# Last stage of a fused four-layer model: on GpSimd, the gather of a later expert is issued ahead of the scatter of an earlier one

## What was changed

On POOL, the loop is shifted by two experts. After the first three gathers the order is gather 3, gather 4, gather 5, scatter 0, gather 6, scatter 1, and so on to gather 15, scatter 10, and then scatters 11 to 15. Waits, buffers, transfers and the other engines' programs stay as they are.

```diff
                 for e in range(3):
                     gather(e)
-                for e in range(E):
-                    scatter(e)
+                for e in range(E + 2):
                     if e + 3 < E:
                         gather(e + 3)
+                    if e >= 2:
+                        scatter(e - 2)
                 for p in range(2):
                     pool.wait_ge(added[p], E // 2 * MOVED)
```

## The computation

```python
B, S, D, O, E = (8, 512, 256, 256, 16); K = 64
probs = jax.nn.softmax(einsum('bsd,de->bse', x, Wg) + bg, axis=-2)
vals, idx = jax.lax.top_k(jnp.transpose(probs, (0, 2, 1)), K)
tok = x[bidx, idx]
h = relu(einsum('bekd,edo->beko', tok, w1) + b1b)
h = relu(einsum('bekd,edo->beko', h, w2) + b2b)
h = einsum('bekd,edo->beko', h, w3) + b3b
outputs = zeros((B, S, O)).at[bidx, idx].add(h * vals[..., None])
```

## The kernel as it stood

| what | value |
|---|---|
| time before, median of 3 runs | 5554.3 us (5542.16 to 5558.44) |
| the profiled execution | 5548.52 us, span 5546.8 us |
| busy share of the span | PE 84%, PEld 71%, VectorE 44%, ScalarE 28%, POOL 11% |
| experts' block of L3, first transpose to the end of the span | 5190.73 to 5546.8 us |
| granted TensorE clock from 5250 to 5365 us, share of full speed | 0.80 |
| in that stretch of 115.00 us, busy | PE 68.24 us, POOL 52.04 us, VectorE 17.32 us, ScalarE 12.64 us |

### Its profile

The page is one execution under the profiler, slowest core; times in us unless marked ns, Lnnn a source line. Parts: engine busy times, 40 slices in busy tenths (PEclk is TensorE's granted clock), DMA queues, the critical chain, the costliest instruction groups (busy, mean ns, idle before and its releaser), DMA issues. The chain is left out here.

```text
span 5546.8 us, 203685 instructions
## 1 busy us (share of the span) xinstructions
PE 4668.2 (84%) x84710; PEld 3945.5 (71%) x84710; DVE 2446.6 (44%) x13761; ACT 1573.8 (28%) x9151; POOL 610.8 (11%) x597
## 2 busy tenths in 40 slices
PE   6775558999999999679999459965999999998655
PEld 5775137888888888568888336654999999997333
DVE  1113864455555555234444313325565565655211
ACT  2222222333333333222222001101444444444111
POOL 0000000121121201300100310013000000000244
PEclk6555565799999999869999779985555555555877
DMA  0000010243343434600000212212000000000333
GB/s 36 2 2 17 0 48 3 91 140 129 135 138 137 142 120 153 214 30 2 2 2 2 106 54 71 68 39 83 4 4 4 4 4 4 4 4 16 83 81 66
DMA packets 136913, 311.54 MB, mean 56 GB/s; under 512 B 17522, under 2 KB 104846, under 8 KB 120420
## 3 DMA queue, kind: packets, MB, share of 16 engines
q0 software_dynamic: 41856, 188.63, 10.7%
q1 hardware_dynamic: 89042, 104.96, 5.9%
q10 hardware_dynamic: 5138, 5.25, 0.3%
HBM read 238.61 MB, written 63.71 MB: 55 GB/s over the span
## 5 line engine op out<-in xcount | busy, mean ns | idle before, releaser
L319 PE MATMUL l_ifg<-l_lo,l_wp 128*128 128x8 f16 x12288 | 569.4, 169 | 3.1 <-DVE l_lo L414 3.0
L319 PE MATMUL l_ifg<-l_hi,l_wp 128*128 128x8 f16 x12288 | 559.9, 169 | 13.5 <-DVE l_hi L409 11.3
L319 PEld LDWEIGHTS l_ifg<-l_hi,l_wp 128*128 128x128 f16 x12288 | 451.1, 105 | 110.8 <-DVE l_hi L409 110.8
L319 PEld LDWEIGHTS l_ifg<-l_lo,l_wp 128*128 128x128 f16 x12288 | 462.4, 105 | 5.1 <-DVE l_lo L414 4.2
L363 ACT ACTIVATE l_s_if<-l_ifg 128x16 f32<-128x16 f32 x1024 | 187.4, 183 | 667.4 <-PE l_ifg L319 605.3
L1018 PE MATMUL l_ps_h<-l_rowsT,l_wbuf 128*128 128x128 f32 x1920 | 343.7, 298 | 24.2 <-issue 16.6
L398 DVE TENSOR_TENSOR l_fc<-l_s_if,l_cell 128x8 f32<-128x8 f32 x1024 | 171.4, 167 | 359.8 <-ACT l_s_if L363 358.3
L298 PE MATMUL l_ifg<-x_T,l_wx 128*128 128x128 f32 x768 | 293.9, 489 | 20.2 <-DVE l_wx L383 20.2
L1028 PE MATMUL l_ps_y<-l_wbuf,l_hid 128*128 128x256 f32 x960 | 298.1, 407 | 4.7 <-DVE l_y L1234 4.7
L1018 PEld LDWEIGHTS l_ps_h<-l_rowsT,l_wbuf 128*128 128x128 f32 x1920 | 271.1, 196 | 35.6 <-issue 20.9
L118 PE MATMUL l_pre<-l_hi,l_wp 128*128 128x8 f16 x4096 | 196.2, 171 | 105.8 <-ACT l_hi L211 105.8
(11 more groups left out here) (411 smaller groups left out, 11166.3 us busy)
## 6 DMA issues: line engine op xcount, KB each, us to landing
l2f_w<-in_L_ffn_W_dram SPq DMA_DIRECT2D x21, 1024.0 KB, 13.8
l_rows<-l_expert_in SPq DMA_DIRECT2D x120, 128.0 KB
l_expert_out<-l_y SPq DMA_DIRECT2D x120, 128.0 KB
l3f_w<-in_L_ffn_w_dram SPq DMA_DIRECT2D x48, 256.0 KB, 3.0
expert_in<-l2r_zeros SPq DMA_DIRECT2D x1, 5124.0 KB, 17.2
l2e_rows<-expert_in SPq DMA_DIRECT2D x7, 732.0 KB
expert_out<-l2e_y ACTq DMA_DIRECT2D x7, 732.0 KB
x_T<-in_xT_dram SPq DMA_DIRECT2D x1, 4096.0 KB, 12.9
```

Of the source, the lines that this page charges most:

```text
L319: last = nc.tensor.matmul(sums(p, g, m)[:, at:at + B], wp[:, part, k, cols(g, m)], state[j][:, k], start=False, stop=True, skip_group_chec ...
```

## Forecast, written ahead of the run

It took the experts' block as a loop through TensorE and POOL, with POOL's issues slower than TensorE afterwards. Waits of 116.9 us plus 25 us of clock make 142 us, less some 6 us: net about 136 us, 5418 us, range 5402 to 5440.

## On the chip

New time over old: 0.9754, so faster.

The changed kernel took 5417.1 us (median of 4 runs, 5413.15 to 5420.61), against 5556.4 us of the kernel before beside it: ratio 0.9754, 95% interval 0.9734 to 0.9773, 139 us less by the medians and 137 us by the ratio. The profiled execution spans 5418.3 us. Counted from the first transpose of the experts' block to the end of the span, the block took 5418.3 - 5198.96 = 219.3 us, before 5546.8 - 5190.73 = 356.1 us: the gain there is 136.7 us. The two profiled spans differ by only 128.5 us, because the stages before this block, which the change leaves alone, took 8.2 us longer in the execution profiled after; over the six profiled executions of this document the block starts between 5187.57 and 5198.96 us.

The account below looks back on a forecast made before the run.

Parts of the forecast that it names:

- 13 waits of TensorE: Experts' block: 13 of 14 gather waits, 116.9 us, go once gathers are issued right after the transposes freeing their buffer.
- The pauses also cost TensorE its clock: Transposes and third layer behind a pause run at the lower clock; some 2 us in each of 12 rounds return, 25 us.
- the forecast's 2 us a round: Experts' block: paused rounds less their pause last 14.3 or about 13.5 us, against 11.7 us unbroken; some 2 us come back.
- POOL becomes the limit: Experts' block: POOL's issues cost 12.8 us an expert, above TensorE's 11.7 us, giving back some 6 us.
- the forecast's late last scatters: End of the experts' block: the last scatters start some 6 us later than TensorE would allow.
- the rest of POOL's lag: POOL falls about 11 us behind over ten experts; two res buffers and gathers ahead absorb most of that.
- The sum: Whole kernel: 142 us gained, less some 6 us from POOL, net about 136 us, giving 5418 us.
- The first term: Experts' block: TensorE's waits, 116.9 us, and slower instructions behind them, 25 us, go: together 142 us.
- the second: Experts' block: what POOL gives back, as the last scatters start some 6 us later.
- The way to a slower kernel: POOL's issues slow from 12.8 to over 23 us an expert beside busier engines, some 5580 us; slower given 0.02.

Follow-up runs that it names:

- the 20 fillers: The kernel before with 20 extra 128x512 matmuls, results unread, in each of TensorE's 13 pauses: 5627.5 us against 5551.3 us, ratio 1.014.

## Review

### Why the prediction was right

Forecast were 5418 us and a faster kernel; measured were 5417.1 us, ratio 0.9754 (0.9734 to 0.9773) to the kernel before. The main cause is that TensorE no longer waits for gathers that stood on POOL behind a scatter waiting for a later result: 13 pauses of 9.0 us, 116.9 us in all, are gone, and with them 29.2 us of slower instructions behind the pauses, most of it the lower clock. POOL gives 9.3 us of these 146.1 us back, which leaves 136.7 us in the experts' block. The steps of the forecast, one by one:

- *Gathers issued as soon as their buffer is free are early enough for 13 waits of TensorE to vanish, 116.9 us.* Right. The waits for gathers fell from 126.3 us in 14 to 9.5 us in one, that of the fill. It takes only the order of one expert: with gather and scatter merely exchanged in each pass of the loop the kernel took 5423.3 us, and ten waits of about 1 us were left.
- *The pauses also cost TensorE its clock, 25 us in 12 rounds.* The mechanism is right, the size somewhat small. From the first transposes to the last third layer TensorE needed 5524.33 - 5190.73 = 333.6 us before, and 5385.98 - 5198.45 = 187.5 us in a run of the changed kernel with half of its scatters left out, in which no round waited for a gather or for POOL; less the 116.9 us, 29.2 us remain, 13 x 2.2 us. The forecast took 12 rounds of some 2 us. That the pause is the cause, and not the order or the landing of the gathers, was shown by the kernel before with idle matmuls of 8.6 us put into each pause: it ran 24.7 us shorter in the block (ratio 0.9957, 0.9941 to 0.9974), with the granted clock at 1.00 where it had been at 0.80, transposes of 1.09 us instead of 1.97 us, and gathers no earlier than before. So about 25 of the 29.2 us are the clock's; of the rest, an estimated 2.7 us are the overlap of matmuls that each stop breaks, which the forecast's 2 us a round held without naming it. The Trainium skill's page "TensorE: Matmul & The Clock Gate", Part 1, says that the lower of the engine's two clock levels (1.2 and 2.4 GHz) is the resting state and that activity lifts it. The trace agrees, with a granted clock of 0.50 over the transposes behind a pause of 9.05 us.
- *POOL becomes the limit, at 12.8 us of issues an expert against TensorE's 11.7 us, and gives back about 6 us.* Right in kind: measured were 12.84 us against 11.57 us, and POOL does not idle from its first gather to the issue of scatter 10. With two of each expert's four scatters left out, the block fell from 219.3 to 206.1 us, of which the shorter last scatter accounts for 2.5 us. The size was 9.3 us, not 6. The end came 27.7 us behind the start of the last third layer instead of 22.5 us, 5.2 us more, which is the forecast's late last scatters, nearly as sized. But the forecast let the two `res` buffers absorb the rest of POOL's lag, and they did not absorb all of it: VectorE had to wait for a scatter to land before it could refill one, and TensorE's part grew by 191.66 - 187.53 = 4.1 us of waits. The forecast also left out that a scatter with no gather before it waits some 3 us for the landing of the one before, five times at the end, so that such a scatter took 10.1 us of POOL's time and not 7.4 us; that this kept POOL from catching up is worked out from these rows and not shown by a run of its own.
- *The sum, 142 - 6 = 136 us.* Measured were 146.1 - 9.3 = 136.7 us. The first term was 4.1 us too small and the second 3.3 us, and these errors nearly cancel; the forecast's one microsecond of error is in part luck.
- *The way to a slower kernel, issues of POOL that slow down beside busier engines.* It did not come: the median issue of a gather took 999 ns before and after, of a scatter 1555 and 1543 ns, and the median time from issue to landing went from 2.8 to 2.9 us for a gather and stayed at 3.8 us for a scatter, while VectorE's busy time in a stretch of 115 us rose from 17.3 to 33.7 us and the DMA share of the block's middle reached 0.66. The Trainium skill's page "DMA: Bandwidth & Descriptors", section "SWDGE vs HWDGE vs iDMA", warns that VectorE can lock GpSimd out of the memory in which it builds descriptors when it runs in its two-port mode. No run here shows whether VectorE ran in that mode, and nothing of the kind shows in these durations.

### What to carry to other kernels

When one in-order engine issues both the loads of later work and the stores of earlier work, put a load ahead of any store that waits for a result which comes after the load's own condition; read from the timeline how many rounds early its condition is met. Count a pause of TensorE that costs it its clock (here 9 us; about 1 us did not) twice, as idle time and as the slow instructions behind it, and take the round without a pause from the trace itself (here the round of the fill, 11.7 us). Then add up what the issuing engine must do per round, landings that it has to wait out included: here it was the next limit.

### What the runs showed of the hardware

- A pause of 9 us sent TensorE back to the lower clock (0.50 in the round shown, transposes of 1.97 us) in every round, while pauses of about 1 us (1.07 us in the row shown, transposes of 1.09 us) did not; matmuls whose result nobody reads were enough to hold the clock.
- A matmul of float32 data stands in the trace as two instructions (x40 for the 20 fillers, x16 for the 8 matmuls of a third layer), but a transpose of float32 data as one (x8 for 8). A matmul of 128x512 took 17.17 / 20 = 0.86 us at the upper clock; whoever sizes work by the time of one instruction in the trace gets twice the time.
- Indirect DMAs cost POOL the same whether it idled between them, as before, or not, as after: 0.30 us between two issues, 1.0 us for a gather and 1.55 us for an accumulating scatter of 128 rows.
